# First projection in another order, tokens modulated once: a fused transformer block on eight cores

## The chip, the cores and the metric

The program runs on all 8 cores of one Trainium2 chip, without any exchange between them. Each core has its own share of the tokens: two cores share one of the four sequences, each computes keys and values for all 512 tokens of it and queries, attention and feed-forward for its own 256. The metric is the device time in microseconds of the slowest core; lower is better.

## The reference, cut to what matters

```python
mod = (_silu(L0_c) @ L0_wmod).reshape(L0_c.shape[0], 6, 1, -1)
sa, ca, ga, sb, cb, gb = (mod[:, 0], mod[:, 1], mod[:, 2], mod[:, 3], mod[:, 4], mod[:, 5])
...
h = _layernorm(x, axis=-1) * (1 + ca) + sa
x = x + ga * _L0_attn_ref(h, L0_attn_W_qkv, L0_attn_b_qkv, L0_attn_W_out, L0_attn_b_out)
h = _layernorm(x, axis=-1) * (1 + cb) + sb
x = x + gb * _L0_ffn_ref(h, L0_ffn_Wg, L0_ffn_Wu, L0_ffn_Wd, L0_ffn_Ga, L0_ffn_Gb, L0_ffn_Ua, L0_ffn_Ub, L0_ffn_Da, L0_ffn_Db, L0_ffn_Wr, L0_ffn_temperature)
return x
```

The attention has 16 heads of 32 columns with a rotary turn of queries and keys and a causal mask. The feed-forward has 8 experts, all of which run for every token and are weighed by a router; the first two have low-rank additions. Everything is float32. `x` is 4 x 512 x 512.

## The kernel before

**Products in halves.** A float32 operand is held as a rounded high half and a low half, the difference between the value and the high half. ScalarE (ACT) writes the high half (for weights `high(k)`, L453, into `w_hi`), then VectorE (DVE) or GpSimd (POOL) writes the low one (`low(k)`, L658 on DVE, L355 on POOL, into `w_lo`). A product is three matmuls, helper `three`: high times high (L1035), high times low (L1036), low times high (L1037). The table `ON_DVE` says which engine makes the low half of weight piece k; a piece is 128 x 1024, 512 KB.

**Order.** Every engine runs a list that is written out by hand in its own block; semaphores tie the lists together. SyncE (SP) issues all loads from one list, `SEQ`: four pieces of modulation weights (`mod`), six weight pieces 0 to 5, eight more `mod` pieces, then the other weights. They land in a ring of six buffers (`raw`), so piece i is only issued once piece i-6 has been used: a `mod` piece after its second DVE product, a weight piece once its low half is made. Piece 10, the fifth `mod` piece, thus waits for `low(0)`, piece 11, the sixth, for `low(1)`.

**Head.** The tokens are normalised and transposed into the four banks `BS` to `BS+3` of PSUM, one for each chunk c of 128 columns of the model. The modulation is a product of a vector with `wmod`: ACT scales rows (L498), DVE adds (L738), POOL adds two parts (`fold`, L360), TensorE (PE) sums over the partitions (L1045). DVE then writes the modulated tokens `ht` of a chunk from PSUM (L686), ACT their high half `h_hi` (L458), DVE (chunks 0 and 1, L695) or POOL (chunks 2 and 3, L365) their low half `h_lo`. The first projection `qk_tile(0)` takes keys of all tokens (512 columns) and queries of its own (256), chunk after chunk. ACT adds the bias (L466, L467), the rotary turn follows on DVE (`rotate`: a shuffle L702, times sine L706, plus L709) and POOL (times cosine, L373), then high and low halves (ACT L473, POOL L379), which go out to DRAM and come back in another layout (`stack_out`, `stack_in`). There are four such groups of four heads; every group takes this way.

**Attention** runs in groups too; after the fourth, `o_high` (ACT, L524), `o_low` (DVE, L784) and the output projection `project` end it, whose last chunk stands alone.

**Second norm.** For each of the two tiles t of 128 own tokens: sum with the residual (L893), statistics and moments (L661, L666), square root on ACT (L517), reciprocal (L670), normalised tokens (L674), four transposes on PE (L1314), modulation. ACT (L612) makes chunks 0 and 1, DVE (L686) chunks 2 and 3, each of them twice from PSUM: once rounded into `h2_hi`, once in full into `h2`. DVE then takes the difference (L916). The feed-forward begins with the low-rank products `low_rank_high` (L1196) and `low_rank_low` (L1203), then the router's logits, then the experts.

## Time and profile before

| | |
|---|---|
| median of the two runs shown | 279.03 us (277.6 and 280.46) |
| the profiled execution, its own time | 279.51 us |
| its span on the slowest core (core 7) | 278.0 us |
| span of the other cores | 272.8 to 276.6 us |
| busy, core 7: PE, PE weight loads, DVE, ACT, POOL | 86%, 76%, 66%, 50%, 25% |
| chain that ended last: PE, DMA, DVE, SP queue, ACT, POOL | 61%, 18%, 5%, 5%, 4%, 2% |
| DMA | 49.88 MB, mean 179 GB/s |

The chain that ended last is followed back from the last instruction, at each step to what released it. It tells where a microsecond counts: the 61% on PE lie for the most part in the feed-forward, the 18% on DMA for the most part in the first 90 us. The timeline tells for each engine when each instruction began, how long it took, and in brackets how long the engine was idle before it and what ended that.

### The profile page before, as it was taken

The numbers are of one execution on the slowest core, as the hardware profiler recorded it, in microseconds if no ns is written. First come the engines' busy times: TensorE is split into PE (matmuls) and PEld (weight loads), VectorE is DVE, ScalarE is ACT, GpSimd is POOL, SyncE is SP. The second block draws the span as 40 slices with busy tenths as digits, with TensorE's granted clock in tenths as the row PEclk, the third lists the DMA queues.
The fourth block names the chain that finished last, engine by engine and source line by source line (L and its number), as shares of the span: only waits on it lengthen the run. The fifth ranks groups of instructions, "written<-read, shape, count | busy, mean of one in ns | idle before, by whom it ended". The sixth has DMA issues, their size and how long they took to land.

```text
span 278.0 us, 5233 instructions; the slowest of 8 cores (272.8 to 278.0 us)
## 1 busy us (share of the span) xinstructions
PE 239.2 (86%) x1724; PEld 211.1 (76%) x1724; DVE 184.4 (66%) x299; ACT 140.0 (50%) x234; POOL 69.6 (25%) x47
## 2 busy tenths in 40 slices
PE   0073998699986999389999999999999999999994
PEld 0063787487664867279999899898998989999982
DVE  1387699599783653664877778687967766672255
ACT  2363773367567377784745536553555434641200
POOL 5066454744566273791000000000000000000000
PEclk9995799799999589857999999999999999999999
DMA  6899877969969942373584385684466558000001
GB/s 139 213 341 289 279 233 198 329 163 253 215 193 243 295 138 81 114 219 123 154 265 150 123 271 189 241 258 172 184 205 195 174 169 285 6 0 2 0 0 75
DMA packets 16298, 49.88 MB, mean 179 GB/s; under 512 B 1808, under 2 KB 3088, under 8 KB 16272
## 3 DMA queue, kind: packets, MB, share of 16 engines
q1 hardware_dynamic: 16272, 49.55, 58.8%
q8 instruction: 14, 0.23, 0.4%
q14 instruction: 12, 0.10, 0.1%
HBM read 45.88 MB, written 3.67 MB: 178 GB/s over the span
## 4 chain that ended last, share of the span: by engine, by line
PE 61%; DMA 18%; DVE 5%; SPq 5%; ACT 4%; issue 4%; POOL 2%; DVEq 0%; ACTq 0%; POOLq 0%
PE ps L1035 17%; PE ps L1036 17%; PE ps L1037 17%; DMA raw<-in_pieces 7%; DMA qk_scratch<-qkh 6%; DMA hx<-qk_scratch 3%; SPq L308 2%; DMA stk<-qk_scratch 2%; SPq L290 2%; ACT w_hi L453 2%; PE ps L1166 1%; DVE rope L706 1%; PE ps L1105 1%; PE ps L1196 1%; POOL w_lo L355 1%
## 5 line engine op out<-in xcount | busy, mean ns | idle before, releaser
L1035 PE MATMUL ps<-hx,w_hi 128*128 128x256 f32 (+1 forms) x288 | 84.3, 293 | 4.2 <-DVE hx L695 4.2
L1037 PE MATMUL ps<-hx,w_lo 128*128 128x256 f32 (+1 forms) x288 | 83.6, 290 | 0.0
L1036 PE MATMUL ps<-hx,w_hi 128*128 128x256 f32 (+1 forms) x288 | 83.5, 290 | 0.0
L658 DVE TENSOR_TENSOR w_lo<-raw,w_hi 128x1024 fp32r<-128x1024 f32 x50 | 59.0, 1226 | 13.1 <-ACT w_hi L453 12.4
L453 ACT ACTIVATE w_hi<-raw 128x1024 fp32r<-128x1024 f32 (+1 forms) x62 | 60.8, 1032 | 11.0 <-PE ps L1037 6.5
L1035 PEld LDWEIGHTS ps<-hx,w_hi 128*128 128x128 f32 x288 | 55.2, 192 | 6.6 <-issue 5.6
L1036 PEld LDWEIGHTS ps<-hx,w_hi 128*128 128x128 f32 x288 | 55.4, 192 | 1.0
L1037 PEld LDWEIGHTS ps<-hx,w_lo 128*128 128x128 f32 x288 | 55.2, 192 | 0.9
L548 ACT ACTIVATE stk<-probs 128x512 fp32r<-128x512 f32 x16 | 10.1, 632 | 50.7 <-DVE probs L800 50.7
L355 POOL TENSOR_TENSOR w_lo<-raw,w_hi 128x1024 fp32r<-128x1024 f32 (+1 forms) x12 | 27.2, 2289 | 10.4 <-ACT w_hi L453 9.9
L1037 PE MATMUL ps<-w_hi,stk 128*128 128x512 f32 x72 | 28.5, 396 | 0.0
L1036 PE MATMUL ps<-w_lo,stk 128*128 128x512 f32 x64 | 25.3, 396 | 0.0
L1035 PE MATMUL ps<-w_hi,stk 128*128 128x512 f32 x64 | 25.3, 395 | 0.0
L805 DVE TENSOR_TENSOR stk<-probs,stk 128x512 fp32r<-128x512 f32 x16 | 11.1, 692 | 13.9 <-ACT stk L548 13.9
L800 DVE TENSOR_TENSOR probs<-rope,ps 128x512 f32<-128x512 f32 x16 | 11.0, 686 | 13.0 <-PE ps L1037 11.7
L508 ACT ACTIVATE probs<-ps 128x448 f32<-128x448 f32 (+1 forms) x24 | 12.3, 525 | 11.4 <-PE ps L1133 6.5
L719 DVE TENSOR_REDUCE mx<-ps 128x1 f32<-128x512 f32 x16 | 10.8, 688 | 8.3 <-PE ps L1107 8.1
L1037 PEld LDWEIGHTS ps<-w_hi,stk 128*128 128x128 f32 x72 | 13.5, 188 | 3.2
L1105 PE MATMUL ps<-stk 96*128 96x512 f32 (+1 forms) x24 | 11.5, 525 | 5.2 <-DMA stk<-qk_scratch 5.2
L1059 PE MATMUL ps<-tab,xv 128*128 128x128 f32 x16 | 3.4, 399 | 14.4 <-DVE xv L674 14.4
L360 POOL TENSOR_TENSOR probs<-probs 128x256 f32<-128x256 f32 x12 | 10.6, 896 | 18.5 <-DVE probs L738 18.0
L1059 PEld LDWEIGHTS ps<-tab,xv 128*128 128x128 f32 x16 | 3.1, 220 | 14.4 <-issue 14.4
(187 smaller groups left out, 431.6 us busy)
## 6 DMA issues: line engine op xcount, KB each, us to landing
raw<-in_pieces SPq DMA_DIRECT2D x72, 512.0 KB, 4.9
qk_scratch<-qkh SPq DMA_DIRECT2D x8, 384.0 KB, 7.2
stk<-qk_scratch SPq DMA_DIRECT2D x6, 256.0 KB, 5.6
stk<-qk_scratch SPq DMA_DIRECT2D x3, 384.0 KB, 4.6
xv<-in_x SPq DMA_DIRECT2D x4, 256.0 KB, 5.1
trig<-in_trig SPq DMA_DIRECT2D x1, 768.0 KB, 9.4
stk<-qk_scratch SPq DMA_DIRECT2D x6, 128.0 KB, 5.6
hx<-qk_scratch SPq DMA_DIRECT2D x2, 256.0 KB, 6.8
```

Of the source, the lines that this page charges most:

```text
L355: nc.gpsimd.tensor_tensor(*split_low(pool, k)).then_inc(lo_pool, 1)
L360: nc.gpsimd.tensor_tensor(mod_sum[:, m % 4, 0, :], mod_sum[:, m % 4, 0, :], mod_sum[:, m % 4, 1, :], ALU.add)\
L453: nc.scalar.activation(w_hi[:, k % NSLOT, 0:width(k)], raw[:, PLACE[WEIGHTS[k]] % NRAW, 0:width(k)], ACT.Copy).then_inc(hi_done, 1)
L508: nc.scalar.activation(probs[:, (u // 3) % 2, u % 3, 0:seen], ps[:, BT + u % 2, 0:seen], ACT.Exp, scale=SCALE)\
L658: V.tensor_tensor(*split_low(dve, k)).then_inc(lo_dve, 1)
L719: last = V.tensor_reduce(mx[:, 1, j:j + 1], ps[:, BS + u, :], AX.X, ALU.max, negate=True)
L800: V.tensor_tensor(mid[:, n % 2, :], sg[:, n % 2, :], ps[:, BU + n % 2, :], ALU.mult).then_inc(mid_done, 1)
L805: V.tensor_tensor(mid_lo[:, e % 2, 2 * c:2 * c + 2, :].rearrange("p f q -> p (f q)"), mid[:, n % 2, :], mid_hi[:, e % 2, 2 * c:2 * c + 2, ...
L1035: mm(out_ap, l_hi, r_hi, start=start and n == 0, stop=False)
L1036: mm(out_ap, l_hi, r_lo, start=False, stop=False)
L1037: last = mm(out_ap, l_lo, r_hi, start=False, stop=stop and n == len(parts) - 1)
L1105: mm(ps[:, BS + u, c0:c0 + keys], stk_of(g)[0:KHL, j, S + t * P:S + (t + 1) * P], stk_of(g)[0:KHL, j, 0:keys], start=True, stop=False)
```

## The change

It has three parts.

In the **head**, ACT writes `h_hi` straight from PSUM with the modulation in the same instruction, instead of rounding DVE's `ht`. Since ACT and DVE now read the same banks, they take them in turns: DVE chunks 1, 0, 3, 2 and ACT 0, 1, 2, 3, with waits so that they never read one bank at once. `qk_tile(0)` runs all products with `h_hi` first and those with `h_lo` at the end. POOL no longer folds the first four `mod` pieces (PE sums both parts itself, with twice the matmuls); `low(0)` moves from POOL to DVE; the low halves of chunks 1 and 3 are POOL's, those of 0 and 2 DVE's, and POOL makes them before `low(1)`.

At the **end of attention**, the last chunk's `output`, `o_high`, `o_low` go in two halves of 128 tokens.

In the **second norm**, ACT writes only `h2`, seven of the eight 128 x 128 blocks, DVE the eighth; DVE copies `h2` into `h2_hi` two chunks at a time. Tile 0 is normalised before the statistics of tile 1, in two halves of columns. Two of the weight roundings on ACT come after the square roots instead of before. The low halves of weight pieces 12 to 15 move from POOL to DVE, two after `h2_low`, two between the low-rank factors.

```diff
-ON_DVE = [2 <= k < 6 or k >= EARLY for k in range(NW)]
+ON_DVE = [k != 1 and k < 6 or k >= EARLY - 4 for k in range(NW)]
@@ POOL's list @@
-                for m in range(4):
-                    fold(m)
-                low(0)
+                h_low(1)
+                h_low(3)
                 low(1)
-                h_low(2)
-                h_low(3)
@@ ACT's list @@
                 def h_high(c):
-                    act.wait_ge(ht_done, c + 1)
-                    nc.scalar.activation(h_hi[:, c, :], ht_of(c), ACT.Copy).then_inc(h_hi_done, 1)
+                    if c % 2:
+                        act.wait_ge(ht_done, c)
+                    nc.scalar.activation(h_hi[:, c, :], ps[:, BS + c, :], ACT.Identity, scale=modT[:, NC + c:NC + c + 1],
+                                         bias=modT[:, c:c + 1]).then_inc(h_hi_done, 1)
...
-                for k in range(11, EARLY):
+                for k in range(11, EARLY - 2):
                     high(k)
                 for t in range(NQ):
                     deviation(NT + t + 1, slice(t, t + 1))
+                    high(EARLY - 2 + t)
...
-                    for dst, done in ((h2_hi, h2_hi_act), (h2, h2_act)):
-                        for c in range(2):
+                    for c in range(NC - t):
@@ DVE's list @@
                 def first_norm_out(c):
                     dve.wait_ge(lnt_ready, c + 1)
+                    if c % 2 == 0:
+                        dve.wait_ge(h_hi_done, c + 1)
                     modulate(0, c, ht_of(c), ps[:, BS + c, :]).then_inc(ht_done, 1)
...
+                low(0)
                 modulation(0)
                 dve.wait_ge(modT_done, 1)
                 dve.wait_ge(mod_read, 1)
+                first_norm_out(1)
                 first_norm_out(0)
-                first_norm_out(1)
+                first_norm_out(3)
+                first_norm_out(2)
                 h_low(0)
-                first_norm_out(2)
-                h_low(1)
-                first_norm_out(3)
+                h_low(2)
...
-                    normalise(xn2[:, t, :], ps[:, BO + t, :], t)
+                    for cols in (slice(0, D // 2), slice(D // 2, D)):
+                        normalise(xn2[:, t, cols], ps[:, BO + t, cols], t)
...
+                def h2_high(t, pair):
+                    chunks, tok = slice(2 * pair, 2 * pair + 2), slice(t * P, (t + 1) * P)
+                    dve.wait_ge(h2_act, min(4 * t + 2 * (pair + 1), 2 * NC - 1))
+                    if t and pair:
+                        dve.wait_ge(h2_dve, 1)
+                    V.tensor_copy(h2_hi[:, chunks, tok], h2[:, chunks, tok]).then_inc(h2_hi_dve, 1)
...
+                low(EARLY - 4)
+                low(EARLY - 3)
...
                 for e in range(NL):
                     lora_low(("ag", e))
+                    low(EARLY - 2 + e)
@@ PE's list @@
+                    if g == 0:
+                        for c in range(NC):
+                            pe.wait_ge(h_hi_done, c + 1)
+                            mm(ps[:, BK, :], wh[:, c, P:2 * P], h_hi[:, c, :], start=c == 0, stop=False)
+                            mm(ps[:, BK, :], wl[:, c, P:2 * P], h_hi[:, c, :], start=False, stop=False)
+                        for c in range(NC):
+                            mm(queries, wh[:, c, 0:P], mine(h_hi[:, c, :]), start=c == 0, stop=False)
+                            mm(queries, wl[:, c, 0:P], mine(h_hi[:, c, :]), start=False, stop=False)
+                        for n, c in enumerate((1, 3, 0, 2)):
+                            pe.wait_ge(h_lo_pool if c % 2 else h_lo_dve, c // 2 + 1)
+                            mm(ps[:, BK, :], wh[:, c, P:2 * P], h_lo[:, c, :], start=False, stop=n == NC - 1)
+                            last = mm(queries, wh[:, c, 0:P], mine(h_lo[:, c, :]), start=False, stop=n == NC - 1)
```

How the lists move, first POOL's after its start (`w_lo<-raw,w_hi` is `low(k)`, `probs<-probs` a fold, `hx<-...` an `h_low`). Before:

```order
L360 TENSOR_TENSOR probs<-probs 128x256 [waits of_head_done,mod_summed]
L360 TENSOR_TENSOR probs<-probs 128x256 [waits mod_summed] x3
L355 TENSOR_TENSOR w_lo<-raw,w_hi 128x1024 [waits hi_done] x2
L365 TENSOR_TENSOR hx<-probs,hx 128x512 [waits h_hi_done] x2
L373 TENSOR_TENSOR rope<-rope,trig 128x768 [waits qk_read,trig_in]
```

And changed:

```order
L368 TENSOR_TENSOR hx<-ht,hx 128x512 [waits of_head_done,ht_done,h_hi_done]
L368 TENSOR_TENSOR hx<-probs,hx 128x512 [waits ht_done,h_hi_done]
L357 TENSOR_TENSOR w_lo<-raw,w_hi 128x1024 [waits hi_done]
L376 TENSOR_TENSOR rope<-rope,trig 128x768 [waits qk_read,trig_in]
L382 TENSOR_TENSOR qkh<-rope,qkh 128x768 [waits qk_hi_done]
```

Four folds and one weight's low half are gone, and `low(1)`, which was made before any token's low half, comes after both.

DVE's list from the modulation's vector to the first rotary turn, before:

```order
L680 COPY modT<-ps 128x4 [waits mod_done]
L681 TENSOR_SCALAR modT<-ps 128x4
L686 TENSOR_SCALAR ht<-ps,modT 128x512 [waits modT_done,mod_read,lnt_ready]
L686 TENSOR_SCALAR ht<-ps,modT 128x512 [waits lnt_ready]
L695 TENSOR_TENSOR hx<-ht,hx 128x512 [waits h_hi_done]
L686 TENSOR_SCALAR probs<-ps,modT 128x512 [waits lnt_ready]
L695 TENSOR_TENSOR hx<-ht,hx 128x512 [waits h_hi_done]
L686 TENSOR_SCALAR probs<-ps,modT 128x512 [waits lnt_ready]
L658 TENSOR_TENSOR w_lo<-raw,w_hi 128x1024 [waits hi_done] x3
L702 STREAM_SHUFFLE rope<-rope 128x768 [waits qk_read]
```

And changed:

```order
L666 TENSOR_TENSOR w_lo<-raw,w_hi 128x1024 [waits hi_done]
L688 COPY modT<-ps 128x4 [waits mod_done]
L689 TENSOR_SCALAR modT<-ps 128x4
L694 TENSOR_SCALAR ht<-ps,modT 128x512 [waits modT_done,mod_read,lnt_ready]
L694 TENSOR_SCALAR ht<-ps,modT 128x512 [waits lnt_ready,h_hi_done]
L694 TENSOR_SCALAR probs<-ps,modT 128x512 [waits lnt_ready]
L694 TENSOR_SCALAR probs<-ps,modT 128x512 [waits lnt_ready,h_hi_done]
L706 TENSOR_TENSOR hx<-ht,hx 128x512 [waits ht_done,h_hi_done]
L706 TENSOR_TENSOR hx<-probs,hx 128x512 [waits ht_done,h_hi_done]
L666 TENSOR_TENSOR w_lo<-raw,w_hi 128x1024 [waits hi_done] x3
L713 STREAM_SHUFFLE rope<-rope 128x768 [waits qk_read]
```

One more weight's low half stands ahead, the four modulated chunks are written one after the other, and both low halves of tokens follow right ahead of the three weights'.

DVE's list in the second norm, changed, from the copies on (`hx<-probs` is `h2_hi` from `h2`):

```order
L930 CAST hx<-probs 128x2x128 [waits mod_read,h2_act]
L930 CAST hx<-probs 128x2x128 [waits h2_act]
L935 TENSOR_TENSOR hx<-probs,hx 128x4x128 [waits h2_hi_dve]
L694 TENSOR_SCALAR probs<-ps,modT 128x128 [waits h2t_ready]
L930 CAST hx<-probs 128x2x128 [waits h2_act]
L930 CAST hx<-probs 128x2x128 [waits h2_act,h2_dve]
L935 TENSOR_TENSOR hx<-probs,hx 128x4x128 [waits h2_hi_dve]
L666 TENSOR_TENSOR w_lo<-raw,w_hi 128x1024 [waits hi_done] x2
```

Where eight modulations stood there is one, and four copies that wait for ACT.

## Rows read from the trace of the kernel before

**Rows 1.** Spans by core: us from first to last instruction, granted clock.
```profile
core 7: 278.0 us, clock 0.930
```
**Rows 2.** Chain that ended last, 0 to 75 us: start us, us, what.
```profile
25.68 7.77 DMA raw<-in_pieces
...
48.72 8.35 DMA qk_scratch<-qkh
```
**Rows 3.** Timeline of PE, then ACT, first projection: start us, us, what, idle before.
```profile
20.46 1.67 PE L1045 MATMUL ps<-ones,probs 128*128 128x1 f32 x8 [0.29 <-POOL probs L360]
...
26.30 0.76 PE L1035 MATMUL ps<-hx,w_hi 128*128 128x512 f32 x1 [4.18 <-DVE hx L695]
...
33.16 0.69 ACT L466 ACTIVATE rope<-ps,tab 128x512 f32<-128x512 f32 x1 [1.39 <-PE ps L1037]
```
**Rows 4.** Timeline of DVE, 22 to 38 us.
```profile
22.23 0.16 DVE L680 COPY modT<-ps 128x4 f32<-128x4 f32 x1 [1.87 <-PE ps L1045]
...
22.64 1.53 DVE L686 TENSOR_SCALAR ht<-ps,modT 128x512 f32<-128x512 f32 x2 [0.18 <-DVE modT L681]
24.27 1.88 DVE L695 TENSOR_TENSOR hx<-ht,hx 128x512 fp32r<-128x512 f32 x1
...
26.80 0.67 DVE L695 TENSOR_TENSOR hx<-ht,hx 128x512 fp32r<-128x512 f32 x1
...
29.97 3.73 DVE L658 TENSOR_TENSOR w_lo<-raw,w_hi 128x1024 fp32r<-128x1024 f32 x3 [1.77 <-ACT w_hi L453]
...
34.35 1.06 DVE L702 STREAM_SHUFFLE rope<-rope 128x768 f32<-128x768 f32 x1
35.59 1.51 DVE L706 TENSOR_TENSOR rope<-rope,trig 128x768 f32<-128x768 f32 x1 [0.17 <-DVE rope L702]
37.27 0.96 DVE L709 TENSOR_TENSOR rope<-rope 128x768 f32<-128x768 f32 x1 [0.17 <-DVE rope L706]
```
**Rows 5.** Timeline of POOL, 20 to 37 us.
```profile
20.96 4.65 POOL L355 TENSOR_TENSOR w_lo<-raw,w_hi 128x1024 fp32r<-128x1024 f32 x2
27.75 2.60 POOL L365 TENSOR_TENSOR hx<-probs,hx 128x512 fp32r<-128x512 f32 x2 [2.14 <-ACT hx L458]
34.42 1.86 POOL L373 TENSOR_TENSOR rope<-rope,trig 128x768 f32<-128x768 f32 x1 [4.07 <-ACT rope L467]
```
**Rows 6.** DMA issues at 18.2 us (weight piece 4), then at 31.5 us: count, size, us to landing.
```profile
raw<-in_pieces SPq DMA_DIRECT2D x1, 512.0 KB, 10.2
...
raw<-in_pieces SPq DMA_DIRECT2D x1, 512.0 KB, 4.0
```
**Rows 7.** Timeline of ACT, 28 to 39 us.
```profile
28.83 2.94 ACT L453 ACTIVATE w_hi<-raw 128x1024 fp32r<-128x1024 f32 x3
...
38.32 0.85 ACT L473 ACTIVATE qkh<-rope 128x768 fp32r<-128x768 f32 x1 [0.45 <-DVE rope L709]
```
**Rows 8.** Timeline of PE, ACT and DVE, second norm, in order of time.
```profile
112.62 0.47 PE L1035 MATMUL ps<-w_hi,hx 128*128 128x512 f32 x1 [0.63 <-DVE stk L784]
...
116.53 0.28 ACT L517 ACTIVATE sd<-mv,eps 128x1 f32<-128x1 f32 x1
...
118.84 0.81 DVE L674 TENSOR_SCALAR rope<-ps,mv,rstd 128x512 f32<-128x512 f32 x1
...
120.98 0.81 ACT L612 ACTIVATE hx<-ps,modT 128x128 fp32r<-128x128 f32 x2 [0.15 <-PE ps L1314]
...
121.59 0.55 PE L1196 MATMUL ps<-hx,w_hi 128*128 128x256 f32 x1 [0.70 <-ACT hx L612]
```
**Rows 9.** Timeline of POOL and DVE at 122 us.
```profile
122.24 3.55 POOL L355 TENSOR_TENSOR w_lo<-raw,w_hi 128x1024 fp32r<-128x1024 f32 x1
...
122.28 1.28 DVE L916 TENSOR_TENSOR hx<-probs,hx 128x512 fp32r<-128x512 f32 x2
```
**Rows 10.** Timeline of DVE and PE, first experts.
```profile
146.47 0.69 DVE L805 TENSOR_TENSOR stk<-probs,stk 128x512 fp32r<-128x512 f32 x1 [0.83 <-ACT stk L548]
...
150.55 0.28 PE L1196 MATMUL ps<-stk,w_hi 128*128 128x256 f32 x1
```

More of the change, by code:

```diff
@@ L271, in adaln_program @@
         lora_part = lambda key, part: lora[:, key[1], int(key[0] == "down"), part, :]
+        HT_ORDER = (1, 0, 3, 2)
         R_LOGITS, R_Z, R_DIST = 2, 3, 7
+        token_parts = lambda g: [slice(0, Q)] if g < NG - 1 else [slice(t * P, (t + 1) * P) for t in range(NQ)]
         quadrant = lambda n: slice(n * DK, (n + 1) * DK)
@@ L523, in o_high @@
                         wait_stage(act, ("v",))
-                    nc.scalar.activation(o_hi[:, c, :], o[:, c, :], ACT.Identity, bias=bias[:, 2 * NG + c:2 * NG + c + 1])\
-                      .then_inc(o_hi_done, 1)
+                    for n, cols in enumerate(token_parts(c)):
+                        act.wait_ge(o_done, c + n + 1)
+                        nc.scalar.activation(o_hi[:, c, cols], o[:, c, cols], ACT.Identity, bias=bias[:, 2 * NG + c:2 * NG + c + 1])\
+                          .then_inc(o_hi_done, 1)
                 def lora_high(key):
@@ L560, in _ @@
                 high(1)
+                act.wait_ge(modT_done, 1)
+                act.wait_ge(mod_read, 1)
+                act.wait_ge(lnt_ready, NC)
                 for c in range(NC):
@@ L919, in _ @@
                 sums_of(0)
+                moments(0)
                 residual(1)
-                moments(0)
+                second_norm(0)
                 sums_of(1)
-                second_norm(0)
                 moments(1)
@@ L1040, in mod_columns @@
                 def mod_columns(m):
-                    pe.wait_ge(mod_folded, m + 1)
+                    if m >= 4:
+                        pe.wait_ge(mod_folded, m - 3)
+                    else:
+                        pe.wait_ge(mod_summed, 2 * (m + 1))
+                    parts = 1 if m >= 4 else 2
                     for k in range(2):
                         col = 2 * m + k
-                        last = mm(ps[:, BM, col:col + 1], mod_sum[:, m % 4, 0, k * P:(k + 1) * P], ones[:, 0:1], start=True, stop=True)
+                        for h in range(parts):
+                            last = mm(ps[:, BM, col:col + 1], mod_sum[:, m % 4, h, k * P:(k + 1) * P], ones[:, 0:1],
+                                      start=h == 0, stop=h == parts - 1)
                     last.then_inc(mod_done, 1)
                 def mod_row(m):
-                    pe.wait_ge(mod_folded, m + 1)
+                    pe.wait_ge(mod_folded, m - 3)
                     q, half = divmod(m - 8, 2)
@@ L1076, in qk_tile @@
                     for c in range(NC):
-                        last = three(ps[:, BQ, 0:Q].rearrange("p (b n) -> p b n", b=NT),
+                        last = three(queries,
                                      [(wh[:, c, 0:P], wl[:, c, 0:P], mine(h_hi[:, c, :]), mine(h_lo[:, c, :]))],
```

57 lines of the change are left out of this document (32 added, 25 removed).

## The prediction

> **What bounds the kernel now.** I read the cores first: core 7 is the slowest, with 278.0 us [rows 1], and the profiled execution took 279.51 us, 1.5 more than that span and 0.5 above the median of the two runs shown. The sum below is made against 279.51. Then the chain that ended last. From about 130 us to the end it is PE alone, so nothing there is to be had. Up to 90 us it is a ladder: a load lands or a projection ends, the rotary turn follows on DVE, the halves go out to DRAM, come back, and the next group waits for them [rows 2]. What the first rotary turn gains, all that follows gains; what the first projection gains without the turn is lost.
>
> In the head, PE starts the projection at 26.3 and ACT reads its result at 33.16, so it takes 6.9 us [rows 3]. DVE starts the turn at 34.35, right behind the bias, and ends it at 38.23 [rows 4]. Before that it has made three weights' low halves, 29.97 to 33.70: it was ready 0.65 us before the turn's input was. That is the first thing to see: PE's projection and DVE's list are nearly level there.
>
> The second thing are DVE's uneven durations. The low half of 128x512 takes 1.88 us at 24.27 and 0.67 at 26.80 [rows 4]. The long one ends at 26.15, 0.54 us after POOL's weights end at 25.61 [rows 5]. The product with the sine ends at 37.10, 0.82 us after POOL's product with the cosine (36.28). At 122 us it is POOL that takes 3.55 us for what takes 2.33 elsewhere, beside 1.28 us of DVE [rows 5, 9]. So DVE with two operands in SBUF and POOL do not overlap: the later one waits for all of the other. The Trainium skill says the same (SBUF — State Buffer, "Who interferes with whom"): a VectorE instruction with two SBUF inputs contends with a GpSimd instruction that reads SBUF, and the second to issue waits until the first ends. By that rule, the trace agrees; it speaks against this change, and what it would make of the sum is step 4 below, without it the first rival.
>
> **The head, step by step.** (1) The four folds go from POOL and PE sums twice as many columns. The columns ended at 22.13 [rows 3] and DVE read them at 22.23 [rows 4]; eight small matmuls more cost PE under 1 us. DVE now makes `low(0)` first, 1.24 us from 20.1, when ACT has rounded the piece; so the modulation's vector is there at about 21.4, 0.85 earlier. (2) DVE takes 0.77 for each of four chunks (22.64, two in 1.53), ACT 0.69 for a chunk from PSUM (33.16 in rows 3). In turns they end at about 24.8. PE starts at 22.6, 3.7 earlier, and with 6.9 us of the same matmuls it ends at 29.5 against 33.16, if the low halves are there. (3) ACT must first round three weights (2.94 for three [rows 7]); weight piece 4 is issued at 18.17 and lands 10.2 later, at 28.4 [rows 6]. Its rounding ends at 29.4, so the bias starts then: 3.7 earlier at best, and the turn's input is there at 30.7.
>
> (4) But DVE and POOL share one way from 24.8 on. DVE has two low halves of tokens (0.67 each) and three of weights (3.73), POOL has one of tokens (1.30), `low(1)` (2.33), and the cosine (1.86). One after the other that is 10.6 us, less some 0.2 by which neighbours overlap: the turn starts at 35.2, against 34.35. The sine is then no longer held up (0.96 as for the sum, 37.27, instead of 1.51), and the turn ends at 38.4 against 38.23: +0.2. That is the end in which POOL always gets its turn. At the other end DVE keeps the way through its weights: it is done at 33.4, the cosine runs from there to 35.2 beside the shuffle, the turn ends at 37.1: -1.1. The trace shows both habits: DVE's second op went ahead of a waiting POOL at 122.9 [rows 9], and POOL went through whole at 24.3 [rows 4, 5]. I take the middle, **-0.5**.
>
> (5) SP's queue: piece 11 was issued at 25.68, when `low(1)` was done, and landed 7.77 later [rows 2]. Now `low(1)` ends at about 29.8. Four us later at the queue is not four at the landing, as the pieces ahead of it came in until about 32: a piece issued with little ahead took 4.0 [rows 6], so 33.8 instead of 33.45. ACT has products of it, 1.7 us of other work and a rounding before it makes the queries' high half, some 3.4 us: 37.2, no later than the turn (38.32 was the start before [rows 7]). So it costs nothing, cover 1 us. Pieces 12 and 13 move by under 1 us. The copies out of group 0 stand behind piece 14, whose wait, `low(4)`, is over before them.
>
> (6) All other gains of PE in the head, up to 3.7 us, end in a longer wait for group 0's keys to come back: PE's next three tiles were not on the chain.
>
> **End of attention.** DVE's product and difference and ACT's rounding take 1.4 us in a row before PE starts at 112.62 [rows 8]. In halves the second runs beside the first: between 0 and 0.7 gained, I take 0.45.
>
> **Second norm.** ACT took the first square root at 116.53, having rounded until then; now it comes about 1.3 us earlier, and tile 0 is normalised and transposed earlier by as much. Tile 1, normalised in the first tile's shadow before (118.84), gains 0.5. But ACT writes tile 0 only when the second square root and one more weight (0.98) are done, at about 119.0. Two of its blocks take 0.81 with 0.71 from start to start [rows 8], so seven take 2.5: 121.5. A copy by DVE follows, for which no row stands: at most 0.48 (a 256-wide difference at the same place), at least 0.2 (a tiny op). The nearest is the 0.67 for twice the width; I take 0.35. PE starts at 122.1 instead of 121.59 [rows 8]: **+0.5**, with the 0.45 of the split in it. By the Trainium skill (VectorE: DVE Perf Modes, on the errata) a copy with 256 values in its double mode costs 58 + 128 cycles of 0.96 GHz, an estimate of 0.19 us, which would make it +0.35. The ends are -0.6 (ACT finds the halves earlier and the seven blocks hide) and +1.5 (each hand-over from ACT to DVE and on to PE costs 0.3 more).
>
> **The experts.** DVE gets four weights more, 4.9 us. Two fall in its idle time before the low-rank factors, two push its list by 2.4. The low half for the first down projection was ready at 147.16, PE wants it at 150.55 [rows 10]: 3.4 of cover, cost 0. POOL ends early, and nothing of the experts waits for it.
>
> **Sum**: 279.51 - 0.5 + 0.5 = 279.5, and 279.0 on the scale of the median. I forecast **279.3 us, no change**, own range 278.2 to 280.6.
>
> **Rivals.**
> *The lead is kept.* If DVE and POOL overlap more than step 4 has it, the turn starts at 30.7, behind the bias. For it: 3.7 us of PE's lead are real, and the chain goes through this place. Against: the ends at 26.15 and 37.10. Piece 11 then bounds at 33.8 + 3.4 = 37.2 against 38.32 + 0.85: -2.0. With the second norm at its good end that is 279.51 - 2.0 - 0.6 = 276.9. Chance 0.27.
> *POOL loses the way, and piece 11 with it* (slower). DVE goes through its two low halves and two weights, 24.8 to 28.5, and POOL's chunk 3 waits, which it needs before `low(1)`; with `low(4)` between, `low(1)` ends at 33.2 and piece 11 is issued then. It lands at 37.2 at the earliest, the queries' high half starts at 40.6 instead of 38.32: +2.3; with +0.5 that is 282.3. It decides from the moment at which piece 11 is issued later than about 31. For it: 122.9 in rows 9. Against: POOL's op can start in any gap of DVE's list. Chance 0.15.
> *The second norm is worse than its row says*: +1.5 and no gain ahead: 281.0. Chance 0.1.
> The forecast keeps 0.48.
>
> **Range**: 276.6 to 282.0 leaves out the outer halves of both rivals, 2 in 10. 2% is about what a measurement of this kernel can tell from no change, here 5.6 us, and no case reaches it. Some chance stays for what the profile does not show: faster 0.06, same 0.90, slower 0.04.
>
> **What would show it.** PE's first projection matmul at about 22.6 (step 2); the bias at 29.5; DVE's start of the first shuffle near 35 and its end near 38 (step 4), with durations over 1.22 for weights beside POOL; POOL's `low(1)` ending near 30 and piece 11 landing by 34.5 (step 5); PE's wait for group 0's keys grown by up to 3.7 us (step 6); PE's first low-rank matmul about 9.9 us after the last projection chunk starts, not 9.0; PE without a gap in the experts. If the first copy out of group 0 goes out more than 1.5 us earlier or later than 39.2, step 4 or 5 is wrong.

## The result, and the profile after

The changed kernel took 283.60 us (median of 11 runs, 281.77 to 287.09), the kernel before 281.27 in the same session. The ratio of the two is 1.0137, 95% interval 1.0086 to 1.0188: slower, by less than the 2% that one measurement can tell with ease, but by more than its interval. Some executions of every kernel are some per cent slower on one die or on both: the ratios and the mean spans below leave them out, the medians do not, and the profiles of e2, y2 and y4 are of such executions. I had forecast no change, 279.3, in a range of 276.6 to 282.0. On the scale of the 279.03 us from which the forecast set out, the ratio makes 282.9, just outside that range. The profiled execution took 281.55 us.

```profile
core 0: 273.5 us, clock 0.955
core 1: 277.5 us, clock 0.950
core 4: 279.8 us, clock 0.962
core 7: 280.0 us, clock 0.963
```

Cores 4 and 7 are 2.3 us longer than the next [rows 1 for before]. Since the slowest core varies by chance, I compare stretches on all eight cores; the table gives medians over them (the last three rows are means), in us from the start. "Turn" is the rotary turn, "vector" the modulation's vector.

| | before | after |
|---|---|---|
| last modulation sum on DVE | 19.1 | 19.0 |
| copy of the vector starts | 22.4 | 22.5 (25.1 and 25.3 on cores 4, 7) |
| first projection matmul | 26.4 | 23.8 |
| first bias | 33.4 | 31.0 |
| rotary turn starts | 34.6 | 36.1 |
| its high half starts (turn ended) | 38.5 | 39.5 |
| piece 11 issued | 25.7 | 31.2 |
| first scores | 52.0 | 53.0 |
| from the vector's copy to the turn's high half | 16.2 | 17.0 |
| first residual to first low-rank matmul | 7.9 | 9.1 |
| from there to the end | 157.1 | 157.6 |

**Head, core 1.** DVE first, then ACT, then POOL; start, duration, engine, line, and in brackets the idle time ahead with what ended it.

```profile
22.11 0.15 DVE L688 COPY modT<-ps 128x4 f32<-128x4 f32 x1
22.92 1.53 DVE L694 TENSOR_SCALAR ht<-ps,modT 128x512 f32<-128x512 f32 x2 [0.59 <-DVE modT L689]
25.39 0.81 DVE L694 TENSOR_SCALAR probs<-ps,modT 128x512 f32<-128x512 f32 x1 [0.22 <-ACT hx L459]
26.71 1.78 DVE L706 TENSOR_TENSOR hx<-probs,hx 128x512 fp32r<-128x512 f32 x1
28.41 7.33 DVE L666 TENSOR_TENSOR w_lo<-raw,w_hi 128x1024 fp32r<-128x1024 f32 x3
35.68 1.05 DVE L713 STREAM_SHUFFLE rope<-rope 128x768 f32<-128x768 f32 x1
```

```profile
21.14 1.06 ACT L453 ACTIVATE w_hi<-raw 128x1024 fp32r<-128x1024 f32 x1 [0.27 <-DMA raw<-in_pieces]
39.09 0.85 ACT L475 ACTIVATE qkh<-rope 128x768 fp32r<-128x768 f32 x1 [1.95 <-DVE rope L720]
```

```profile
24.75 1.28 POOL L368 TENSOR_TENSOR hx<-ht,hx 128x512 fp32r<-128x512 f32 x1 [19.56 <-ACT hx L459]
27.91 2.84 POOL L357 TENSOR_TENSOR w_lo<-raw,w_hi 128x1024 fp32r<-128x1024 f32 x1
31.76 2.90 POOL L376 TENSOR_TENSOR rope<-rope,trig 128x768 f32<-128x768 f32 x1 [1.02 <-ACT rope L469]
```

The three weights' low halves take 7.33 us where they took 3.73 [rows 4], on all eight cores: `low(1)` and then the product with the cosine, which the earlier bias lets go earlier, take turns with them. POOL stood idle until 24.75, though the second weight piece was rounded at 22.2 on this core (21.4 in the median). The turn's high half follows DVE's turn at once; ACT had been idle for 1.95 us.

**Second norm, core 7**: PE, then ACT, then DVE.

```profile
119.29 1.11 PE L1359 MATMUL ps<-tab,rope 128*128 128x128 f32 x4 [1.53 <-DVE rope L682]
122.42 0.55 PE L1240 MATMUL ps<-hx,w_hi 128*128 128x256 f32 x1 [2.02 <-DVE hx L930]
```

```profile
118.13 1.04 ACT L453 ACTIVATE w_hi<-raw 128x1024 fp32r<-128x1024 f32 x1
119.08 2.23 ACT L620 ACTIVATE probs<-ps,modT 128x128 f32<-128x128 f32 x6
122.17 0.46 ACT L620 ACTIVATE probs<-ps,modT 128x128 f32<-128x128 f32 x1 [0.87 <-DVE probs L694]
```

```profile
119.97 0.29 DVE L930 CAST hx<-probs 128x256 fp32r<-128x256 f32 x1 [0.37 <-ACT probs L620]
122.80 0.29 DVE L930 CAST hx<-probs 128x256 fp32r<-128x256 f32 x1 [0.52 <-ACT probs L620]
```

PE waits 2.02 us for the copies where it waited 0.70 [rows 8]. ACT's first block comes behind the rounding of a weight, and its seventh waits 0.87 us for DVE's own block, which stands on DVE behind the low half of tile 0.

**Experts, core 7**: PE at the end of the first down projection, and DVE from 31 us earlier up to that projection's factor (L804).

```profile
159.49 0.47 PE L1305 MATMUL ps<-w_hi,stk 128*128 128x512 f32 x1 [1.49 <-DVE stk L804]
```

```profile
128.56 1.23 DVE L666 TENSOR_TENSOR w_lo<-raw,w_hi 128x1024 fp32r<-128x1024 f32 x1
130.71 1.23 DVE L666 TENSOR_TENSOR w_lo<-raw,w_hi 128x1024 fp32r<-128x1024 f32 x1
132.18 0.17 DVE L964 COPY rope<-ps 128x16 f32<-128x16 f32 x1 [0.17 <-DVE rtemp L962]
158.92 0.43 DVE L804 TENSOR_TENSOR stk<-ps,stk 64x256 fp32r<-64x256 f32 x1
```

The two low halves between the low-rank factors put the router's first copy 1.9 us later: it comes 9.8 us behind the first low-rank matmul, and 7.9 on core 7 of x1 below, where they are gone. From there it is 26.74 us to the factor of the first down projection in both, a list almost without a gap, for which PE waits 0.75 to 1.49 us on seven of eight cores; before, one core waited 0.72.

### The profile page after: what moved, and what is told of

Same layout as the page of the kernel before. It is cut to its first block, busy times and chain, and to the rows that moved or that the text cites. A ratio compares the mean times of both kernels' runs of the same rounds, so it can differ in the third digit from the quotient of the medians.

```text
span 280.0 us, 5276 instructions; the slowest of 8 cores (273.5 to 280.0 us)
## 1 busy us (share of the span) xinstructions
PE 239.6 (86%) x1740; PEld 211.9 (76%) x1740; DVE 190.9 (68%) x305; ACT 139.8 (50%) x234; POOL 53.8 (19%) x38
## 4 chain that ended last, share of the span: by engine, by line
PE 61%; DVE 14%; issue 8%; ACT 7%; DMA 7%; SPq 1%; DVEq 1%; ACTq 0%
PE ps L1060 15%; PE ps L1061 14%; PE ps L1062 14%; DVE w_lo L666 5%; DMA xv<-in_x 3%; PE ps L1075 3%; DMA stk<-qk_scratch 3%; PE ps L1149 2%; PE ps L1151 1%; ACT stk L490 1%; DMA qk_scratch<-qkh 1%; PE ps L1090 1%; PE ps L1210 1%; ACT w_hi L453 1%; PE ps L1181 1%
## 5 line engine op out<-in xcount | busy, mean ns | idle before, releaser
L1060 PE MATMUL ps<-hx,w_hi 128*128 128x256 f32 (+1 forms) x280 | 80.5, 288 | 0.9 <-DVE w_lo L666 0.9
L1061 PE MATMUL ps<-hx,w_hi 128*128 128x256 f32 (+1 forms) x280 | 80.1, 286 | 0.0
L1062 PE MATMUL ps<-hx,w_lo 128*128 128x256 f32 (+1 forms) x280 | 80.1, 286 | 0.0
L666 DVE TENSOR_TENSOR w_lo<-raw,w_hi 128x1024 fp32r<-128x1024 f32 x55 | 68.6, 1291 | 11.6 <-ACT w_hi L453 10.9
L1060 PEld LDWEIGHTS ps<-hx,w_hi 128*128 128x128 f32 x280 | 53.3, 190 | 2.2 <-issue 1.4
L1061 PEld LDWEIGHTS ps<-hx,w_hi 128*128 128x128 f32 x280 | 53.3, 190 | 0.9
L1062 PEld LDWEIGHTS ps<-hx,w_lo 128*128 128x128 f32 x280 | 53.2, 190 | 0.5
L1061 PE MATMUL ps<-w_lo,stk 128*128 128x512 f32 x64 | 25.3, 396 | 0.0
L1060 PE MATMUL ps<-w_hi,stk 128*128 128x512 f32 x64 | 25.3, 395 | 0.0
L357 POOL TENSOR_TENSOR w_lo<-raw,w_hi 128x1024 fp32r<-128x1024 f32 (+1 forms) x7 | 14.9, 2143 | 9.7 <-ACT w_hi L453 9.2
L1149 PE MATMUL ps<-stk 96*128 96x512 f32 (+1 forms) x24 | 9.8, 458 | 5.7 <-DMA stk<-qk_scratch 5.7
L500 ACT ACTIVATE probs<-raw,scT 128x256 f32<-128x256 f32 x24 | 10.6, 501 | 8.1 <-DMA raw<-in_pieces 8.0
```

What stands on the lines that cost most here:

```text
L357: nc.gpsimd.tensor_tensor(*split_low(pool, k)).then_inc(lo_pool, 1)
L500: nc.scalar.activation(mod_sum[:, m % 4, h, :], w[:, 2 * h, :], ACT.Copy, scale=scT[:, 2 * h:2 * h + 1])\
L666: V.tensor_tensor(*split_low(dve, k)).then_inc(lo_dve, 1)
L1060: mm(out_ap, l_hi, r_hi, start=start and n == 0, stop=False)
L1061: mm(out_ap, l_hi, r_lo, start=False, stop=False)
L1062: last = mm(out_ap, l_lo, r_hi, start=False, stop=stop and n == len(parts) - 1)
```

## The experiments

"Mean core" is the mean span of all eight cores over the timed executions, less that of the kernel before beside it; its error is 0.3 to 0.5 us. The changed kernel stands at +2.7 (277.5; before 274.9, from the next session). Rows of different sessions can be compared only by way of the kernel before, so that a difference of two such rows has an error of about 0.5. y3 rests on three executions.

| | ratio, 95% interval | mean core |
|---|---|---|
| the change | 1.0137 [1.0086, 1.0188] | +2.7 |
| e4 head only | 1.0145 [1.0107, 1.0184] | +3.3 |
| e5 end only | 1.0128 [1.0084, 1.0172] | +2.1 |
| e1 folds back | 1.0141 [1.0081, 1.0201] | +3.8 |
| e2 low(1) first | 0.9960 [0.9909, 1.0012] | +0.1 |
| z1 e2, piece 11 late | 1.0055 [1.0015, 1.0096] | +1.0 |
| x4 e4, low(1) first | 0.9996 [0.9951, 1.0040] | -0.1 |
| y1 before, lows moved | 0.9991 [0.9950, 1.0032] | -0.5 |
| x1 e2, two lows on POOL | 0.9950 [0.9913, 0.9988] | -0.9 |
| x2 e2, rounding later | 0.9970 [0.9937, 1.0003] | -1.0 |
| x3 e2, both | 0.9839 [0.9784, 0.9894] | -2.6 |
| y2 end only, mended | 0.9952 [0.9900, 1.0003] | -1.0 |
| y4 x3, two writes | 0.9890 [0.9837, 0.9944] | -3.2 |
| y3 x3, PE warmed | 0.9861 [0.9798, 0.9925] | -3.4 |
| z2 y4, three folds | 0.9894 [0.9855, 0.9932] | -2.9 |
| z3 y4, PE warmed | 0.9809 [0.9740, 0.9879] | -4.3 |

**e4 and e5: one half of the change at a time.** Each is the diff above, cut to its half.

> The kernel before with only the head of the change: column sums over unfolded halves, the high halves from PSUM, the first projection's high halves first, POOL's new list; no edit of the last output group, the second norm or the experts. Theory (the loss is in three places, head +1.1, second norm +1.2, experts +0.9 in the milestones): the first scores come 1.1 us later than before (53.0 against 52.0 as medians over the cores), the end 1.1 us (0.4%) later, so a ratio near 1.004 to 1.006. Rival (the head's delay is swallowed by the attention, as in my forecast the lead was to be): ratio 1.000, the end within 0.3 us of before. Rival (the head carries all of it): ratio 1.012 or more.

> The kernel before with only the end of the change: the last group of outputs split by tokens, the new second norm (each block written once, copies on DVE) and four more low halves on DVE instead of POOL; the head is as before. Theory: the first residual comes 0.4 us earlier (split), the first low-rank matmul 1.2 us later after it (9.1 against 7.9), and the first down projection waits 1.3 us for its low-rank factors, so the end is 1.5 to 2.2 us later than before, ratio 1.006 to 1.008. Rival (my forecast: split -0.45 and second norm +0.5 cancel, the experts are covered): ratio 1.000.

Head alone: +3.3 in all, and the ratio is above what I expected, as is that of e5. The first scores come 0.8 us later, but that median by itself says little: in e5 and y1, which have the old head, they come at 53.0 too. The time from the vector's copy to the turn's high half is steadier. It is 17.0 us on every core of e4 and of the change; before, e5 and y1 have 15.3 to 16.9, with means of 15.9 to 16.2. So the head itself loses about 1 us. What I had not counted is behind the second norm: from the first low-rank matmul to the end it takes 159.3 us (mean), before 157.1. End alone: 9.1 us in the norm, 158.0 behind it, +2.1. The halves add up to 5.4 and the change is 2.7; y1 below shows why. Neither half pays.

**e1 and e2: the head's two suspects.** e1 gives POOL its folds back, and each column is summed once; e2 moves one line.

```
                 pool.wait_ge(of_head_done, 1)
+                for m in range(4):
+                    fold(m)
                 h_low(1)
...
-                    parts = 1 if m >= 4 else 2
+                    parts = 1
```

```
                 pool.wait_ge(of_head_done, 1)
+                low(1)
                 h_low(1)
                 h_low(3)
-                low(1)
```

> The changed kernel with POOL's four folds of the first modulation pieces given back, so that the column sums need 8 matmuls and not 16 (all counted in PE's own way); POOL's list behind them as in the change (h_low(1), h_low(3), low(1)). Theory (the doubled column sums cost PE's list its lead on cores where each takes 0.21 us): from the last sum to the copied modulation vector 2.5 to 3.5 us on every core, where the change has 6.0 on two cores; the two longest cores fall to the level of the others, and the slowest core gains 1 to 2 us on the change. Rival (the folds cost as much as the sums, before's 2.5 to 4.4 us): no difference of the slowest core beyond 0.3 us.

> The changed kernel with POOL splitting the second weight piece (low(1)) before its two chunks of hidden states instead of behind them. Theory (POOL idles from 21 to 25 us with that piece's high half ready, so its low half can lie there): low(1) runs 21.3 to 24, piece 11 is issued 5 us earlier (26 instead of 31.2), the modulation piece behind it no longer holds ACT (1.8 to 4.3 us on the traces); the three low halves on DVE lose their partner and take 3.7 instead of up to 7.3 us; the turn starts 1 us earlier and the end comes 0.5 to 1 us earlier than with the change. Rival (POOL's low(1) then meets DVE's four modulated chunks, and h_low(1) and h_low(3) come 1 us or more later, which PE needs for the end of the projection): no gain, or a loss of up to 1 us.

e1: neither. From the last sum to the vector it takes 3.6 to 5.3 us on the eight cores (before 2.5 to 4.4, change 2.1 to 3.2 and twice 6.0): on core 1 POOL's four folds take 5.94 us, for 4.44 on core 7 before, and `low(0)` on DVE, which they now meet, is what I take to be the reason. The first scores come at 55.7. Taking the folds away was right in the middle and wrong on some cores. e2: the theory, and more than it said; the mean core is level with before. Core 1:

```profile
21.13 2.35 POOL L357 TENSOR_TENSOR w_lo<-raw,w_hi 128x1024 fp32r<-128x1024 f32 x1 [15.94 <-ACT w_hi L453]
```

```profile
31.54 3.48 DVE L666 TENSOR_TENSOR w_lo<-raw,w_hi 128x1024 fp32r<-128x1024 f32 x3
34.95 1.06 DVE L713 STREAM_SHUFFLE rope<-rope 128x768 f32<-128x768 f32 x1
```

The low halves take 3.48 us again (this core's vector came 3 us later than above, by PE's pace; the turn starts earlier all the same). As medians the turn starts at 32.4 and not 36.1, its high half at 37.2 and not 39.5, the first scores at 50.6 and not 53.0.

**z1: sharing, or the late piece?** On top of e2, SP holds piece 11, and all that stands behind it in its queue, until ACT has added the first projection's bias.

```
+                    if i == 11:
+                        sp.wait_ge(qk_read, 1)
```

> The kernel of e2_low1_first with SP holding the issue of piece 11 until the first bias has been added (about 31 us), as late as in the changed kernel (31.2). Theory (moving low(1) first helped because DVE's three low halves lost their partner: 3.5 us where the changed kernel has 7.3; the late piece costs the chain nothing, as ACT has 3.4 us of slack behind the turn's start there): the turn starts at 32.4 us as in e2_low1_first, the three low halves take 3.5 to 3.7 us, and at most 1 us comes back at the turn's end, where ACT now waits for the piece ahead of its high half: the first scores by 51.6. Rival (the late piece was the loss): the first scores at 53.0 as in the changed kernel.

The theory was right up to the turn's start, 32.6, and for the low halves, 3.5 us. Behind it the rival seemed right, as the first scores come at 53.4. ACT on core 1:

```profile
39.93 0.91 ACT L502 ACTIVATE probs<-raw,scT 128x256 f32<-128x256 f32 x2 [4.54 <-DMA raw<-in_pieces]
42.17 0.83 ACT L477 ACTIVATE qkh<-rope 128x768 fp32r<-128x768 f32 x1
```

DVE's turn had ended at 39.3; the high half waits for ACT, and ACT for piece 11. But in this execution four cores had a late vector, by PE's pace (below), and the median of the first scores holds that too. Counted from each core's vector:

| means of eight cores | change | z1 | e2 |
|---|---|---|---|
| vector to the turn's high half | 17.0 | 15.8 | 14.2 |
| vector to the first scores | 30.4 | 29.8 | 27.7 |
| mean core, as in the table above | +2.7 | +1.0 | +0.1 |

So z1 stands between the two: each of the two delays costs something by itself. How the 2.6 us divide stays open, as the sharing has 0.6 of them at the first scores, 1.2 at the high half and 1.7 in the total. Within z1 four cores (1, 3, 5, 7), on which the piece took about 5 us to land, lose most (16.3 to 17.2 us to the high half); on the other four it took 3.2 to 3.4, and they have 14.5 to 15.2. In the changed kernel the late piece hides behind the sharing: there the high half waits for DVE and ACT is idle before it (1.95 us, row above), so that an earlier piece alone would have shown nothing at this place. That is read from the row; it was not run. `low(1)` in its old place mends both.

**x4 and y1: what waits behind the second norm.** x4 is e4 with the line of e2. y1 is the kernel before with two low halves moved:

```
-ON_DVE = [2 <= k < 6 or k >= EARLY for k in range(NW)]
+ON_DVE = [2 <= k < 6 or EARLY - 4 <= k < EARLY - 2 or k >= EARLY for k in range(NW)]
...
                 h2_low(1)
+                low(EARLY - 4)
+                low(EARLY - 3)
```

> The kernel of e4_head_only with low(1) first on POOL: the new head with its one bad place mended, and everything behind it as in the kernel before. Theory: the first scores come at 50.6 us as in e2_low1_first, 2.1 us earlier than in e4_head_only and 1.3 earlier than before. Behind it the old second norm meets POOL's stream of low halves: on cores where DVE's two low halves of the tokens take 3.5 us and not 1.3, PE idles 0.55 us in the low-rank matmuls and its clock stays at the low level 2 to 4 us longer. Theory: so the end stays 158 to 160 us behind the first low-rank matmul on most cores, and the gain of the head is partly eaten, ratio 0.997 to 1.003. Rival (the loss there in e4_head_only was chance): the stretch is 156.5 and the ratio 0.993.

> The kernel before with one edit: the low halves of pieces 12 and 13 are done by DVE behind the low halves of the tokens, POOL goes on with 14 and 15; head, output group and second norm as before. Theory (in before POOL's stream of low halves runs until about 4 us behind the first low-rank matmul and stretches DVE's two low halves of the tokens from 1.3 to 3.5 us on most executions; PE then idles 0.55 us and its granted clock stays at half 2 to 4 us longer): POOL is now done before those, they take 1.3 us on every core, the low clock ends at 9.9 us behind the first low-rank matmul on every core, and the stretch to the end is 156.5 us where the head-only kernels had 159; ratio 0.992 to 0.996. Rival (the clock's long slump has nothing to do with POOL): some cores still show 12 to 14 us up to the low-rank factors' use, ratio 1.000.

x4: 159.1 us (mean) from the first low-rank matmul to the end, the gap on all eight cores, and the ratio as expected; the first scores came at 51.9, not 50.6, as six cores had their vector only at 24 us (PE's pace, below). The rows of e4, core 7: POOL, DVE, PE.

```profile
110.47 12.22 POOL L357 TENSOR_TENSOR w_lo<-raw,w_hi 128x1024 fp32r<-128x1024 f32 x5 [1.61 <-ACT w_hi L453]
```

```profile
119.77 3.47 DVE L925 TENSOR_TENSOR hx<-probs,hx 128x512 fp32r<-128x512 f32 x2
```

```profile
123.39 2.05 PE L1231 MATMUL ps<-hx,w_hi 128*128 128x256 f32 x8 [0.55 <-DVE hx L925]
```

POOL's stream stretches the tokens' low halves from 1.28 [rows 9] to 3.47 us, and PE idles 0.55. The larger part comes after. The granted clock of PE (second last but two numbers) in e4, and below it in y1, from the first low-rank matmul on, core 7 in both:

```profile
119.00:123.00 4.00, 3.75 (x16) 0.50 0.85 247
123.00:127.00 4.00, 3.62 (x17) 0.50 0.49 156
127.00:131.00 4.00, 4.00 (x20) 0.50 0.01 2
131.00:135.00 4.00, 4.00 (x21) 0.54 0.01 2
```

```profile
122.90:127.00 4.10, 4.09 (x21) 0.57 0.02 4
127.00:131.00 4.00, 4.00 (x33) 0.85 0.64 207
131.00:135.00 4.00, 4.00 (x27) 0.72 0.81 322
```

With the gap the clock stays at half, 1.2 GHz, for 16 us here; without it, it reads 0.85 in the stretch that begins after 4, and 0.72 in the next. The low-rank factors are used 13.8 us behind the first low-rank matmul on four cores of e4 and 11.0 to 12.0 on the others. In y1 there is no gap on any core, it is 9.9 to 10.0 on all eight, and the stretch to the end is 156.3 us. In the kernel before, three of eight cores had the gap, core 7 of the rows not; why it is all eight in e4 and x4 stays open. That is what the changed kernel's four low halves on DVE bought, and why its end costs less with its head than the two apart. y1 itself, with the stretch of the theory and the ratio of the rival, gained only 0.5 us of the mean: some of its cores lost up to 5 us in the last attention group, at a lower clock.

**x1, x2, x3: the end mended**, on top of e2.

```
-ON_DVE = [k != 1 and k < 6 or k >= EARLY - 4 for k in range(NW)]
+ON_DVE = [k != 1 and k < 6 or EARLY - 4 <= k < EARLY - 2 or k >= EARLY for k in range(NW)]
...
-                    high(EARLY - 2 + t)
+                    if t == 0:
+                        high(EARLY - 2)
...
                 table_of(ACT.Exp)
+                high(EARLY - 1)
...
-                    low(EARLY - 2 + e)
```

The first and last piece are x1, the two in the middle x2, all are x3.

> The kernel of e2_low1_first (low(1) first on POOL) with the low halves of pieces 14 and 15 back on POOL; DVE keeps those of 12 and 13. Theory (those two halves, 2.46 us, stand on DVE ahead of the router's chain, which then runs without a gap up to the factors of the first down projection, where PE waits 0.7 to 1.5 us): DVE reads the router's logits 2.5 us earlier relative to the first low-rank matmul (7.3 instead of 9.8 us behind it), the wait at the first down projection is gone on all cores, and the stretch from the first low-rank matmul to the end is 1.3 us shorter (156.5 instead of 157.8). Rival (POOL's low halves meet DVE's copies and low half of token block 0): the stretch from the first residual to the first low-rank matmul grows above 9.1 us, and the gain is lost.

> The kernel of e2_low1_first with ACT's high half of piece 15 moved from ahead of the modulated tokens to behind the load of the exponential's table. Theory (that half, 1.04 us, stands on ACT while token block 0's transposes are done): the first modulated block starts 0.9 us earlier, ACT's third block of tokens 1 and DVE's copies follow 0.6 to 0.7 us earlier, and the stretch from the first residual to the first low-rank matmul takes 8.4 us and not 9.1; the end 0.7 us earlier. Rival (the seventh block waits for DVE's own block, and DVE's copies for ACT's five, in any case): 9.1 us stays.

> The kernel of e2_low1_first with both edits. If each theory holds and they add up: the first residual to the first low-rank matmul 8.4 us, from there to the end 156.5 us, so 2.0 us less than with e2_low1_first, and faster than the kernel before, ratio near 0.990. Rival (POOL's low half of piece 15 now runs against DVE's low halves of the low-rank factors): the second stretch keeps 157 us or more.

x1: theory and rival both. The wait at the first down projection is gone on all cores, and the stretch from the first low-rank matmul takes 156.5 us, not 158.0. But the norm takes 10.2 us, not 9.1. Core 0, POOL and DVE:

```profile
109.23 2.35 POOL L357 TENSOR_TENSOR w_lo<-raw,w_hi 128x1024 fp32r<-128x1024 f32 x1 [0.39 <-ACT w_hi L453]
```

```profile
109.89 2.05 DVE L930 CAST hx<-probs 128x256 fp32r<-128x256 f32 x2 [0.37 <-ACT probs L620]
113.78 0.29 DVE L930 CAST hx<-probs 128x256 fp32r<-128x256 f32 x1 [0.52 <-ACT probs L620]
```

The copies, with one operand, wait for POOL too: 2.05 us for two, 0.29 for one alone; in x3, where POOL is idle there, two take 0.51. x2: 8.5 us in the norm where I had expected 8.4, and 157.8 behind it. x3: 8.5 and 156.8, since with ACT's rounding later POOL's low half falls into DVE's wait for the low-rank factors.

**y2 and y4: is the rest of the change worth its place?** y2 is e5 with both edits, the head as before. y4 is x3 with the modulated tokens written twice, as before; the norm in halves stays. The core of its diff:

```
-                    for c in range(NC - t):
+                    for dst, done in ((h2_hi, h2_hi_act), (h2, h2_act)):
+                        for c in range(2):
...
-                h2_high(0, 0)
-                h2_high(0, 1)
+                h2_modulate(0)
+                h2_modulate(1)
                 h2_low(0)
```

> The kernel of e5_end_only with the mended end: low halves 14 and 15 on POOL, ACT's high half of piece 15 behind the table load; the head as before. Theory (end and head are each worth something once mended): against e5_end_only 2.0 us less, the first scores at before's 52.0, ratio to before 0.990 to 0.994, and x3_both's lead over it is the head's, 0.7 to 1.3 us. Rival (the mended head carries the whole gain of x3_both): ratio 1.000.

> The kernel of x3_both with the modulated tokens as in the kernel before: ACT and DVE each write the high half and the full value of two chunks from PSUM, no copies; the norm in halves and the order of the low halves stay. Theory (writing once and copying puts one more step, ACT's block then DVE's copy, between the transposes and PE): the first low-rank matmul comes 7.4 to 7.9 us behind the first residual and not 8.5, and the end 0.6 to 1 us earlier. Rival (DVE's eight blocks of 0.36 us are then what PE waits for, and the low halves come later): the same 8.5 us, or PE idle ahead of the low-rank low part, and no gain.

y2: about 1 us of the mean less than before, of which the ratio's interval can't tell alone; the norm takes 8.5 and the rest 155.9 us, as in the theory. x3's lead over it is 1.7 us of the mean, a little more than I had said of the head. y4: PE on core 0, as the last row shows, waits 0.70 us again:

```profile
111.47 1.11 PE L1352 MATMUL ps<-tab,rope 128*128 128x128 f32 x4 [1.79 <-DVE rope L683]
113.28 0.55 PE L1233 MATMUL ps<-hx,w_hi 128*128 128x256 f32 x1 [0.70 <-ACT hx L620]
```

7.8 us in the norm, not 8.5, and 0.6 less of the mean core (-3.2 against -2.6), which is hardly more than its error; the ratios, 0.989 and 0.984, overlap. So the core part of the end, one write and a copy, costs 0.7 us of the norm. What can pay there is around it: the output group in halves, with 4.36 us from the last product with the values to the first residual on every core instead of 4.73, and the low halves' new places; the first was not run alone.

**y3, z3, z2: PE's pace in the column sums.** y3 is x3, z3 is y4, each with 56 more transposes of the identity ahead. z2 is y4 with `for m in range(3): fold(m)` first on POOL and one part each of those in the sums.

```
+                for _ in range(56):
+                    nc.tensor.transpose(ps[:, BK, 0:P], ident, ident)
                 for t in range(NT):
                     transposes(t)
```

> The kernel of x3_both with 56 more transposes of the identity on PE ahead of the first norm's, in the 9 us in which PE has nothing to do. Theory (on two to four cores of each trace PE does the 32 column sums at 0.21 us each and not 0.12, although the granted clock reads 1.00, because it had idled until the transposes): the 16 transposes take 2 us and not 3.5, the sums 3.9 us on every core, no core has 6 us from the last sum to the modulation vector, and the slowest core gains 1 to 3 us; ratio 0.980 or less. Rival (the added work draws the granted clock down earlier, into the first projection or the values): the first scores come no earlier, ratio 0.984 or worse.

> The kernel of y4_two_writes with the 56 early transposes of y3_warm_sums. Theory: the work ahead lifts PE to its high pace before the first norm's transposes and sums on the cores where the granted clock stays at 1.00, and is worth 1 us of the mean of all cores as y3_warm_sums was (271.7 against 272.8, from three executions); the mean 271.0, the ratio 0.985. Rival (the granted clock then falls to a half at 14 to 16 us on as many cores as gain, as three of eight did in y3_warm_sums): the mean stays at 271.9.

> The kernel of y4_two_writes with POOL folding the first three modulation pieces again (they lie beside DVE's sums, before low(0) begins), so that PE has 20 column-sum matmuls instead of 32 counted in the trace's units. Theory (PE's sums at 0.21 us each are 6.8 us in one piece on the cores where PE is at its low pace, and the pace is outside the kernel's hands): on those cores the modulation vector comes 2 us earlier, from the last sum to the vector 2.5 to 4.5 us everywhere, the mean of all cores 0.3 to 0.8 us lower than y4_two_writes. Rival (POOL's folds arrive later than the sums they replace, as in e1_folds_back with 4.9 us on all cores): no gain or a loss of 1 us.

The sums of the changed kernel, core 1 and then core 7:

```profile
17.83 3.87 PE L1075 MATMUL ps<-ones,probs 128*128 128x1 f32 x32
```

```profile
18.34 6.83 PE L1075 MATMUL ps<-ones,probs 128*128 128x1 f32 x32
```

They take 0.12 and 0.21 us each, with a granted clock that reads 1.00 on core 7 throughout and on core 1 until 21 us. Warming did not settle it: in y3 two of eight cores, in z3 three, still took 6.8 us. On core 0 of y3 the granted clock had fallen to a half just then:

```profile
14.00:16.00 2.00, 1.57 (x10) 1.56 (x11) 2.00 (x6) 1.36 (x5) 0.00 (x0) 0.77 1.01 350
16.00:18.00 2.00, 2.00 (x12) 2.00 (x11) 2.00 (x7) 1.52 (x5) 0.00 (x0) 0.50 1.03 250
```

The theory's "every core" is wrong. The mean falls by 0.8 and by 1.1 us, each hardly twice its error, and y3's ratio is not below that of x3. Whether that comes through the sums or from elsewhere stays open, as y4's profile had six cores with 6.8 us, and its mean was low none the less. z2: the rival; 6.0 to 6.2 us from the last sum to the vector on five cores, the folds come as late as the sums they replace. z3 is the fastest kernel I ran: 276.06 us (median), 1.9% below the kernel before.

## Why the prediction was wrong, point by point

Counted as means over the cores, the vector comes 0.4 us later and the turn's high half another 0.7 (forecast for both: -0.5), the end of attention gains 0.4 (forecast 0.45), the second norm loses 1.3 (forecast 0.95), and what follows loses 0.45 (forecast 0). That is about 2.5 us, if all of it is passed on, for +2.7 of the mean core. The largest miss is the head's.

**Step 1, mis-sized.** I gave the sums "under 1 us" and the vector a gain of 0.85. It was 0.1 later in the middle and 3 later on cores 4 and 7, the slowest of that execution. I had not seen that the sums form one piece behind the transposes, whose length is PE's pace: 3.7 to 4.0 us on five cores, 5.6 on one, 6.8 on cores 4 and 7.

**Step 2, right in PE's lead, wrong in DVE's end.** PE began 2.6 us earlier and the bias 2.4 earlier, not 3.7. DVE's four chunks ended at 26.2 on core 1, not at 24.8: the vector was 0.7 later than I had it, and two hand-overs, 0.59 and 0.22, were not counted.

**Step 3** follows step 2.

**Step 4, the one that failed for the head.** The mechanism held: from the chunks' end to the turn 9.6 us of work of both engines on core 1, for which I had 10.4. But I took the middle (-0.5) between "POOL always gets its turn" and "DVE keeps the way"; all eight cores did the first, and on a start 1.4 later. The turn ended 0.9 us later. By the Trainium skill (SBUF — State Buffer, "Who interferes with whom") the shared pair is an exclusive lock; the traces agree, with 7.33 us in the change against 3.48 in e2 for three low halves, and 2.05 in x1 against 0.51 in x3 for two copies.

**Step 5 and its rival.** Piece 11 went out at 31.2 and landed at 34.8 (medians), 1.4 and 1.0 later than the step has it. The rival had said that from about 31 it decides. z1, with its issue at 31.9, lost 1.5 us to the high half and 2.1 to the first scores against e2, counted from the vector, for the 2.3 that I had; in the change itself it hid behind step 4. I had that mechanism at 0.15 and costed it as an alternative to step 4, where the two stand side by side. The sign that I had set, the first copy out of group 0 more than 1.5 us off 39.2, failed me in part: its median is 40.4, and on cores 4 and 7, where it went out at 43.0 and 43.2, most of the delay is step 1's, with the vector at 25.1 and 25.3.

**Step 6 held**: the rest of PE's lead ended in waits. Its wait for group 0's keys grew from 3.6 to 5.7 us in the median.

**End of attention held**: 0.37 on every core (4.36 us for 4.73 from the last product with the values to the first residual) for 0.45.

**Second norm, mis-sized.** +0.5 with the split was +0.9 on every core: 1.26 more from the first residual to the first low-rank matmul, less the 0.37. The copy took 0.29, for which I had 0.35. What I left out is that ACT's seventh block waits for DVE's own block, 0.87. My estimate of 0.19 had 58 cycles as the copy's fixed part. By the Trainium skill (VectorE: DVE Perf Modes, on the errata) the measured one is about 150, which gives an estimate of (150 + 128) / 0.96 ns = 0.29 us, and the trace agrees.

**Experts, the step that failed for the end.** "Cost 0" rested on one consumer, the low half for the first down projection. The next one on the same list, the low-rank factor at its end, had less cover, and the list between has almost no gap: 1.9 us of delay arrived there whole and cost PE up to 1.5 us. x1 took it away.

**What no step had**: the kernel before pays 2 to 4 us on some cores for POOL's stream beside the tokens' low halves. [rows 9] show core 7, where DVE came first and POOL waited. The change removed that; the head alone made it worse.

## What to carry to other kernels

When a list is rearranged, ask of every engine that gets idle time what it could do there; the one moved line of e2 was worth 2.6 us of the mean core. When a median over eight cores of one execution moves by 1 us, look at whether a kernel with the same code there has it too, and count from the event that varies. When work goes to another engine's list, follow that list to the first consumer of each later item, not only the nearest. And where two delays end at the same wait, take both away at once before calling either harmless.

## What I had not expected of the hardware

A gap of 0.55 us on PE, in a stretch at half clock, went with up to 3.9 us more until the low-rank factors were used (e4, x4, against y1); that the gap itself keeps the clock down was not tried alone. PE did 128x1 sums at 0.12 or 0.21 us each while the granted clock read 1.00. A copy on DVE with a single operand in SBUF was held by POOL, 2.05 us for two (x1, core 0) against 0.51 (x3).
